# Two attentions of a four-stage transformer kernel: another order of DMA issues, and one transpose two slots earlier

### What does this kernel compute?

```python
# first attention: 16 heads of 16 features, 512 positions, rotary embedding on q and k
scores = jnp.einsum('bdhn,bdhm->bhnm', q, k) / np.float32(np.sqrt(HD))
prob = jax.nn.softmax(scores, axis=-1)
x = jnp.einsum('bhnm,bdhm->bdhn', prob, v)
out = jnp.einsum('oi,bin->bon', Wm, x.reshape(b, d_model, n)) + bm[None, :, None]
...
# second attention: 32 heads of 16, 8 key groups, 256 positions, two masks
scores = jnp.einsum("bgrqd,bgkd->bgrqk", q, k) / jnp.sqrt(jnp.float32(HD))
scores = jnp.where(causal_mask[None, None, None, :, :], -jnp.inf, scores)
scores = jnp.where(padding_mask[:, None, None, None, :], -jnp.inf, scores)
w = jax.nn.softmax(scores, axis=-1)
out = jnp.einsum("bgrqk,bgkd->bgrqd", w, v)
```

### What was edited?

In SyncE's `step` of both attentions `shift_row(b + 1, 0)` is issued sooner and `load_context` in the middle of the step. In the first attention `shift_row` comes after `stack(b + 2, 0)`, which itself is now issued ahead of the write of the second half of the queries; in the second it comes ahead of that stack, and the write of the second half of the queries goes to the end. In the first attention's `ITEMS` the transpose "s" of item b+1 moves from slot 27 to 25, the first half of the output projection from 23 and 25 to 21 and 23, and the second half of the values projection from 21 to 27; ScalarE's and VectorE's steps follow. In the second attention GpSimd splits the keys ahead of the normalisation. How scores are held in PSUM is as before.

```diff
-             ("k", 2, 1, (15, 17)), ("v", 1, 0, (19,)), ("v", 1, 1, (21,)), ("m", -1, 0, (23, 25)),
-             ("s", 1, 0, (27,)), ("m", -1, 1, (29, 31))]
+             ("k", 2, 1, (15, 17)), ("v", 1, 0, (19,)), ("m", -1, 0, (21, 23)), ("s", 1, 0, (25,)),
+             ("v", 1, 1, (27,)), ("m", -1, 1, (29, 31))]
...  first attention, SyncE
+                if has(b + 3) and not (fixed(b) and b == -3):
+                    load_context(b + 3)
                 if has(b):
                     values_out(b, 1)
                 if has(b + 2):
                     swap(b + 2, "k", 1)
+                    stack(b + 2, 0, par)
                     write(b + 2, "q", 1)
-                    stack(b + 2, 0, par)
-                if has(b + 3) and not (fixed(b) and b == -3):
-                    load_context(b + 3)
+                if has(b + 1):
+                    shift_row(b + 1, 0, 1 - par)
+                if has(b):
+                    values_out(b, 2)
                 if has(b + 2):
                     write(b + 2, "k", 1)
-                if has(b):
-                    values_out(b, 2)
-                if has(b + 1):
-                    shift_row(b + 1, 0, 1 - par)
...  first attention, ScalarE and VectorE
-                    if t == 28 and has(b + 1):
+                    if t == 26 and has(b + 1):
                         shift_copy(b + 1, 0)
...
-                    if t in (19, 21) and has(b + 1):
-                        keep_v(b + 1, (t - 19) // 2, 1 - par)
-                    if t == 25 and has(b - 1):
+                    if t in (19, 27) and has(b + 1):
+                        keep_v(b + 1, (t - 19) // 8, 1 - par)
+                    if t == 23 and has(b - 1):
                         add_residual(b - 1, 0)
...  second attention, SyncE
+                if has(b + 3) and not (fixed(b) and b == -3):
+                    load_context(b + 3)
                 if has(b + 2):
                     write_k(b + 2)
                     write_q(b + 2, 0)
                 if has(b):
                     values_out(b, 1)
+                if has(b + 1):
+                    shift_row(b + 1, 0, 1 - par)
                 if has(b + 2):
                     stack(b + 2, 0, par)
-                    write_q(b + 2, 1)
                 if has(b):
                     values_out(b, 2)
-                if has(b + 1):
-                    shift_row(b + 1, 0, 1 - par)
-                if has(b + 3) and not (fixed(b) and b == -3):
-                    load_context(b + 3)
+                if has(b + 2):
+                    write_q(b + 2, 1)
...  second attention, GpSimd
+                if has(b + 2):
+                    split_k(b + 2)
                 if has(b - 1):
                     normalise(b - 1)
                     bias_residual(b - 1)
                 if has(b + 2):
-                    split_k(b + 2)
                     split_q(b + 2, 0)
```

### What did one profiled run look like?

How to read it: one execution, slowest core, us unless ns; L and a number is a source line. 1 busy time by engine, 2 the same in 40 slices (tenths; PEclk the granted TensorE clock), 3 DMA queues, 4 the chain that set the end, 5 groups by cost and what they waited for, 6 DMA issues and landing times. The chain is left out here.

```text
span 3039.3 us, 52698 instructions
## 1 busy us (share of the span) xinstructions
PE 2416.7 (80%) x15697; PEld 957.9 (32%) x15768; DVE 2127.4 (70%) x4149; ACT 1694.7 (56%) x2466; POOL 1346.6 (44%) x1219
## 2 busy tenths in 40 slices
PE   3899999998996116999955888898988851499998
PEld 0222222222221113444423333333333210255554
DVE  3777778787782696888855666666656517688886
ACT  1577777776775356878832444444444320366665
POOL 6656667566621224555522224233232220366664
PEclk9899999999998558999977999898999975799999
DMA  3345455454432311222133333434433324212121
GB/s 117 108 135 147 144 151 140 141 157 133 136 114 75 119 56 53 62 66 67 54 101 81 111 115 108 120 109 120 121 105 111 95 75 173 67 63 62 62 62 49
DMA packets 271805, 310.23 MB, mean 102 GB/s; under 512 B 39664, under 2 KB 182704, under 8 KB 270384
## 3 DMA queue, kind: packets, MB, share of 16 engines
q1 hardware_dynamic: 271664, 308.59, 34.0%
HBM read 195.70 MB, written 95.42 MB: 96 GB/s over the span
## 5 line engine op out<-in xcount | busy, mean ns | idle before, releaser
L588 DVE TENSOR_REDUCE a_mx<-a_ps_m 128x2 f32<-128x1024 f32 x512 | 620.8, 1223 | 205.2 <-PE a_ps_m L416 203.7
L506 ACT ACTIVATE a_pt<-a_ps_s 128x512 f32<-128x512 f32 x1024 | 556.6, 598 | 234.0 <-PE a_ps_s L430 231.3
L2236 DVE CUSTOM_DVE_ANT_0 c_ps_m<-c_ps_m,c_hide 128x256 f32<-128x256 f32 x1024 | 403.3, 457 | 289.7 <-PE c_ps_m L2036 277.8
L2139 ACT ACTIVATE c_pt<-c_ps_s 128x1024 f32<-128x1024 f32 x256 | 262.0, 1023 | 376.6 <-PE c_ps_s L2053 376.2
L430 PE MATMUL a_ps_s<-a_qst,a_kst 49*128 49x512 f16 x1024 | 268.6, 398 | 64.8 <-DMA a_qst<-a_shift 46.3
L440 PE MATMUL a_ps_o<-a_pt,a_vt 128*32 128x512 f32 x2048 | 280.4, 620 | 0.9 <-ACT a_od L492 0.6
L416 PE MATMUL a_ps_m<-a_kst,a_qst 48*128 48x512 f16 x1024 | 239.3, 398 | 8.3 <-DVE a_mx L588 8.2
L1662 POOL TENSOR_TENSOR fint_it<-fint_g,fint_v 128x512 f32<-128x512 f32 x128 | 163.1, 1274 | 141.2 <-ACT fint_g L1503 106.6
L1282 POOL TENSOR_TENSOR fmx_it<-fmx_it,fmx_inv 128x2560 f32<-128x2560 f32 (+2 forms) x35 | 144.8, 4136 | 174.6 <-DVE fmx_inv L1220 174.6
L430 PEld LDWEIGHTS a_ps_s<-a_qst,a_kst 49*128 49x128 f16 x1024 | 72.5, 93 | 428.7 <-ACT a_pt L506 347.5
L2332 POOL TENSOR_TENSOR c_ob<-c_ob,c_rb 128x1024 f32<-128x1024 f32 x16 | 37.7, 2353 | 350.3 <-DMA c_rb<-c_recip 332.2
(11 more groups left out here) (220 smaller groups left out, 4891.6 us busy)
## 6 DMA issues: line engine op xcount, KB each, us to landing
a_values<-a_od SPq DMA_DIRECT2D x64, 256.0 KB, 2.6
c_values<-c_od SPq DMA_DIRECT2D x64, 256.0 KB, 2.2
a_qst<-a_stack_q SPq DMA_DIRECT2D x192, 64.0 KB, 2.8
a_kst<-a_stack_k SPq DMA_DIRECT2D x192, 64.0 KB, 2.8
c_qst<-c_stack_q SPq DMA_DIRECT2D x192, 64.0 KB, 2.3
a_x_t<-x SPq DMA_DIRECT2D x16, 512.0 KB, 5.7
a_c_t<-ctx SPq DMA_DIRECT2D x16, 512.0 KB, 4.5
a_swp_q<-a_raw_q SPq DMA_DIRECT2D x64, 128.0 KB, 2.1
```

The source lines that it names most:

```text
L506: nc.scalar.activation(pt[k % 2][:, 2 * pr + e, :], ps_s[e][:], ACT.Exp, scale=SCALE).then_inc(s["ex"], 1)
L588: nc.vector.reduce_max(mx[:, qc, c, :, j % PR], ps_m[r % 2][:], axis=AX.X).then_inc(s["red"], 1)
L2139: nc.scalar.activation(pt[t % 2][:], ps_s[:].rearrange("p e (r n) -> p (e r) n", n=S), ACT.Exp, scale=SCALE).then_inc(s["ex"], 1)
L2236: last = nc.vector.tensor_tensor_reduce(at, at, hide[par][:, qc, :], 1.0, HIDE, ALU.add, ALU.max, mx[:, qc, c, e, j % PR:j % PR + 1])
```

### How long did it take before?

| | |
|---|---|
| median time | 3041.09 us |
| profiled execution, its time and its span | 3041.12 us, 3039.3 us |
| TensorE matmul busy | 2416.7 us (80%) |
| VectorE busy | 2127.4 us (70%) |
| ScalarE busy | 1694.7 us (56%) |
| GpSimd busy | 1346.6 us (44%) |
| q1 (data transfers), share of 16 engines' span | 34.0% |
| mean granted TensorE clock | 0.898 |

### What was expected?

TensorE was taken to set the time in both attentions. Waits of 46 + 88 us and 24 us of slow matmuls make 158, less about 15 leaves 143 of 3041: 2898 us, range 2868 to 2945.

### Did it help?

The edit saved 5.0% of the run time.

The kernel after the change took 2886.18 us (median of 4 runs, 2878.36 to 2898.66) beside 3039.24 us before: a ratio of 0.950 with a 95% interval of 0.9465 to 0.9536. The profiled execution has a span of 2884.7 us, 154.6 us less than before.

A forecast was written before the change was run, and what follows sets the result against it.

The forecast's parts named there:

- The row would be early in the second attention: Second attention's step: row issued about 1840 to 1842, landed about 1843, before TensorE is ready at 1844.9.
- The row would land some 4 us early in the first attention: First attention: stack issued during the query-split wait, transpose about 3 us sooner, so the row lands some 4 us before need.
- 134 us of waits less 15 us for waits that come up instead: Both attentions: row waits of 46 and 88 us go; about 15 us stay at end steps or come up elsewhere.
- a product two slots sooner: Normalised output: its product now comes two slots sooner, one source within the about 15 us of remaining or new waits.
- The 9 us a step of lateness: Reordered queue makes the normalised output 9 us late in each of 32 steps, adding 288 us; chance of slower 0.03.
- 24 us of slow matmuls: Second attention: matmuls behind the row wait lose an estimated 1.6 us a slot, over 15 steps 24 us.
- a small remainder: Waits on VectorE, ScalarE or the normalised output, or left at the first and last steps: about 15 us together.
- the way to a slower kernel: Stack, later query write and value store run into the next step, delaying the normalised output: 3171 us; chance of slower 0.03.

### Why was the prediction right, and where its steps were not?

The main cause is the place of the shift rows in SyncE's queue. Before, TensorE waited for the row of negated maxima at the start of a step, 46.3 us in the first attention and 87.6 us in the second; after, 0 and 0.7 us. With the order of issues of the first attention put back alone, 38.9 us of these waits returned and the kernel took 2945.47 us instead of 2886.18 (41.4 us of the difference in that attention); with the row's place in the second attention put back alone, 75.4 us returned and it took 2943.99 us. The forecast, 2898 us in a range of 2868 to 2945, holds the 2886.18 us.

- **The row would be early in the second attention: right.** It was expected to be issued some 4 to 6 us behind the transpose of the maxima and to land about 2 us ahead of need. In one step of the trace after it is issued 1.66 us behind the transpose (1711.02 against 1709.36) and 7.0 us ahead of the scores (1718.04), which then wait for ScalarE, 0.22 us.
- **The row would land some 4 us early in the first attention, by the stack issued while the queue waits for the query split and by the transpose two slots, about 3 us, sooner: early as said, but the second reason was not needed.** The waits on the row went to 0, and the queue's waits for the query split fell from 125.8 to 23.3 us. With the slots put back and the new order kept, the kernel took 2883.50 us, as after. The order of issues alone brings the row in time.
- **134 us of waits less 15 us for waits that come up instead: a little off.** The waits on the row fell by 133.2 us, and TensorE's idle time over the whole kernel by 113.6 us (154.6 of span less 41.0 of busy time), so 20 us came up elsewhere. The largest part was of a kind that was named, waits on the normalised output (the attention's result divided by the sums of its exponentials, which the output projection reads). They grew by 5.4 us in the first attention (20.9 to 26.3), where the forecast's reason, a product two slots sooner, fits (21.2 us with the slots put back), and by 15.8 us in the second (32.6 to 48.4), where no product moved. The 9 us a step of lateness that would have made the kernel slower did not come.
- **24 us of slow matmuls: mis-sized.** The same matmuls took 41.0 us less (2416.7 to 2375.7 us): 21.5 us in the second attention, for which 24 had been estimated, and 13.2 us in the first, which had not been counted at all. Another 5.7 us, ahead of the first attention, are chance: six other kernels, each with one part of the change undone or done alone, have 38.0 to 40.0 us of busy time there, as before (39.1), and the profiled execution after has 33.4. Before, behind a wait of 7.52 us for the row, the granted clock is 0.50, the lower of the two levels (1.2 GHz), over the next 3.1 us, and 1.00 again from 4.2 us on. The Trainium skill, "TensorE: Matmul & The Clock Gate", section "HAM oscillation — how this bites in real kernels", tells of waits for data between bursts of matmuls after which the array starts slow again, and pays for it each time; this trace agrees, with the mask matmuls at 1.04 us behind the wait and 0.60 us in the next slot.
- **What the sum did not hold: the context load.** The forecast gave the second attention's gain to the row and put no time to the context load, which the change moved from the end of a step to its middle; a late normalised output was a small remainder in it, or the way to a slower kernel. The change moved the load as well, without a reason in the forecast; as far as the number hangs on that, it was luck. The row's place alone, with nothing else changed, was worth 31.6 of that stage's 89.9 us: the waits on the row fell to 7.7 us, and those on the normalised output rose from 32.6 to 75.1 us. With the change whole but for the context load, put back to the end of the step, the kernel took 2929.27 us. Its second attention is 41.1 us longer than after, with 24.0 us more of waits on the normalised output and 11.2 us more of busy time for the same matmuls. In that place the 512 KB of the load go out right ahead of the store of 256 KB of values, for which the next gather (the issues that read all values back from DRAM) waits, and the gather follows the store after 4.57 us instead of 3.12 (medians of 15 steps); reciprocals, normalisation and the output projection come late with it. TensorE's wait for the row had hidden this before: the store went out 4.9 us behind the load (median), whose median to landing is 4.3 us, and the gather followed the store after 2.30 us. That the load lengthens the store is read from these times; no run changed the load's size or its queue. The Trainium skill, "DMA: Bandwidth & Descriptors", section "Queues, rings and completion order", says that on each DMA engine the descriptors of one queue are consumed in ring order; the longer way of a store issued behind a large load agrees with that.
- **The key split ahead of the normalisation** was given no time in the forecast, and nothing measured speaks against that: with it put back alone the queue waited 76.8 us for the keys, and the kernel took 2898.39 us, 0.9523 of before (0.9475 to 0.9571), which is not told apart from after (0.950). In the profiled execution the second attention was 19.3 us longer, so a small worth stays open.

The parts do not add up, since removing one wait uncovers another: of the second attention's 89.9 us, undoing the row's place takes 57.6, undoing the context load 41.1, and undoing the key split 19.3 in one execution. Which of the moves in the first attention's queue (row, stack, context load) makes its gain was not tried, nor whether the context load would matter in a queue of its own.

### What carries over to other kernels?

On a queue that issues in order, put the small transfer that the bottleneck engine waits for ahead of the large ones that have a step's time, and look at what the issue just ahead of it waits for: here moving its producer two slots sooner left 38.9 of 46.3 us of waits as long as the transfer stood behind a blocked issue, and none were left with the new order alone. Then ask what the removed wait had kept apart; here a 512 KB prefetch and a 256 KB store on the critical chain met once the step was shorter, and the prefetch had to move as well. Count a wait of TensorE with the matmuls behind it: here they took 34.7 us less in the two attentions once 133.2 us of waits had gone.

### What did the hardware show that was not expected?

- The granted clock fell behind waits far shorter than the 7.52 us of before. With the context load put back, a wait of 2.84 us for the normalised output was followed by a clock of 0.52 over the next 2.8 us and a product of 2.72 us instead of 1.47; behind a wait of 1.96 us in the step before, the same product took 1.46 us at a clock of 1.00, but the clock fell right behind it: 0.50 over the next 3.1 us, with the mask matmuls at 1.04 us instead of 0.60.
- The first attention's code, the same in two kernels, took 867.0 us in before and 845.7 us in the kernel with only the second attention's row moved (one execution each), with waits on the row of 46.3 and 29.1 us. With the new order, one execution each of five kernels lay between 809.1 and 817.9 us, with no wait on the row. What shifted between the two with the old order was not traced.
